# Linear attention with a mixture of experts: key sums against the raw z, weights loaded a whole expert ahead, three row buffers

## Chip, cores, metric

The kernel runs on one core of a Trainium2 chip. The metric is the time of one execution on the device in microseconds, as the median of several runs. The engines are PE (TensorE, matmul), PEld (its weight loads, a queue of its own), DVE (VectorE), ACT (ScalarE), POOL (GpSimd) and SP (SyncE, which here only issues DMAs).

## What is computed

Two layers over x of 4096 tokens with 256 channels. Linear attention with 8 heads of 32, then a mixture of 8 experts, of which each token uses 2.

```python
z = layernorm(x)
q, k, v = z @ Wq + bq, z @ Wk + bk, z @ Wv + bv          # each as 8 heads of 32
Q, K = elu(q) + 1, elu(k) + 1
KV = einsum('nshd,nshv->nhdv', K, v / L)
Z = 1 / (einsum('nlhd,nhd->nlh', Q, K.sum(axis=1)) + EPS)
x = x + einsum('nlhd,nhdv,nlh->nlhv', Q, KV, Z) * L
z = layernorm(x)
p = softmax(z @ gate_w.T)                                 # 8 experts, the 2 best, scores made to sum to 1
h = relu(z @ w1[e].T + b1[e])                             # 1024 hidden
x = x + sum over the 2 experts of score * (h @ w2[e].T + b2[e])
```

## The kernel before

Each engine has its own program; they meet only in counting semaphores. Tokens are worked on in 8 groups (NG) of 4 tiles (GT) of 128. There are three stages.

**Stage 1** runs over the groups in slots. DVE's `slot1` normalises group g into `z` while it finishes the keys of group g-1; PE turns z into `zT` (`turn`, L1083), ACT copies that out of PSUM (`zt_copy`), and PE then projects k and v of a tile in one product of 512 columns (`proj`, L1102). DVE adds the bias and copies both to SBUF (L712), ACT takes exp and relu of k (L493, L496), DVE forms phi(K) = min(exp, 1) + relu (`k_fin`, L718), and PE adds phi(K)^T [v, 1] of each head half into a PSUM bank (`add_kv`, L1109, 132 columns). q is projected already turned (`q_chunk`, L1118), made positive (`q_fin`) and stored to DRAM.

Beside it the expert weights are split into two float16 halves, in 16 pieces of 1 MB (w1 and w2 of each expert). One piece a slot: DMA into `stage` (two places), ACT squares and sums it (`w_square`, 128 x 2048, L473 and L476), PE adds over the partitions (`piece_sum`, L1073), DVE makes a power-of-two scale in five small steps (`w_scale`), ACT rounds to the high half (`round_piece`, L459, L462), DVE forms the low half (`low_half`, L655, L658). Pieces 0 to 7 pass in stage 1, 8 to 15 in stage 2.

**Stage 2** runs over the groups again. PE forms numerators and denominators from `qt` and the block-diagonal `kv_bd` (L1153), DVE divides, adds x, takes statistics and the root (`slot2`; `den` at L823 opens a slot), ACT normalises into `rows[:, u]`, one of two row buffers (L529), PE turns, ACT copies, PE computes gate logits (L1164), DVE chooses the experts one slot later and ranks the tokens, and POOL scatters the rows to `scratch` with 8 indirect DMAs a group (L424). ACT may fill a row buffer only when the scatter that read it is done.

**Stage 3** takes 32 double and 8 single tiles of rows, sorted by expert, through both layers (L1211, L1227, L1229) and adds them to the output.

The order on each engine is given by `staged(engine, NG, [(step, lag), ...])`: slot k runs each step for group k - lag; the first four slots are written out and the rest is a loop. For PE in stage 1 the steps are project part 0 (lag 1), turn (lag 0), project part 1 (lag 1).

```python
if part == 0:
    proj(0); proj(1); piece_sum(g, u); proj(2); add_kv(0); proj(3); add_kv(1); q_chunk(0); add_kv(2)
else:
    add_kv(3); q_chunk(1)
```

## Time and profile before

| | |
|---|---|
| median of 3 runs | 695.63 us (693.1 to 696.04) |
| profiled execution, its own time | 698.67 us |
| its span | 696.6 us |
| busy in the span | PE 86%, PEld 63%, DVE 72%, ACT 47%, POOL 26% |
| mean granted TensorE clock | 0.893 of full |
| chain that ended last | PE 57%, DVE 3%, issue 3%, POOL 2%, DMA 2%, ACT 1% |
| moved by DMA | 69.08 MB, 99 GB/s over the span |

The shares are averages over stages that differ. A PE that is busy all the time is not at its peak, since the ends of matmuls are modelled; so a stretch is read by what ended the waits in it. "Idle before" names the engine or DMA whose end released the next instruction.

### The profile page before, as it was taken

The numbers are of one execution on the slowest core, as the hardware profiler recorded it, in microseconds if no ns is written. First come the engines' busy times: TensorE is split into PE (matmuls) and PEld (weight loads), VectorE is DVE, ScalarE is ACT, GpSimd is POOL, SyncE is SP. The second block draws the span as 40 slices with busy tenths as digits, with TensorE's granted clock in tenths as the row PEclk, the third lists the DMA queues.
The fourth block names the chain that finished last, engine by engine and source line by source line (L and its number), as shares of the span: only waits on it lengthen the run. The fifth ranks groups of instructions, "written<-read, shape, count | busy, mean of one in ns | idle before, by whom it ended". The sixth has DMA issues, their size and how long they took to land.

```text
span 696.6 us, 15757 instructions
## 1 busy us (share of the span) xinstructions
PE 600.8 (86%) x4213; PEld 441.3 (63%) x4214; DVE 500.3 (72%) x1346; ACT 329.7 (47%) x595; POOL 180.4 (26%) x152
## 2 busy tenths in 40 slices
PE   6999999582847333899999999999999999998993
PEld 5555555471836321677777777777777777776772
DVE  5899997687688962657677676776767767676762
ACT  2677777252554421444454444544445444444441
POOL 1000000017365553013223132231322313223212
PEclk9999999655555555899999999999999999999998
DMA  8334525458486426123233232232322322223100
GB/s 284 127 121 156 202 96 181 165 200 276 167 264 229 171 89 227 34 50 47 48 46 58 51 46 48 42 57 51 46 48 45 58 50 38 32 42 42 26 5 1
DMA packets 30276, 69.08 MB, mean 99 GB/s; under 512 B 5408, under 2 KB 16672, under 8 KB 28064
## 3 DMA queue, kind: packets, MB, share of 16 engines
q1 hardware_dynamic: 16800, 51.31, 22.0%
q0 software_dynamic: 13440, 17.32, 13.9%
q8 instruction: 18, 0.29, 0.2%
q14 instruction: 18, 0.15, 0.1%
HBM read 41.53 MB, written 28.13 MB: 100 GB/s over the span
## 4 chain that ended last, share of the span: by engine, by line
PE 57%; DVE 3%; issue 3%; POOL 2%; DMA 2%; ACT 1%; DVEq 0%; SPq 0%; POOLq 0%; ACTq 0%
PE ps L1211 27%; PE ps L1227 17%; PE ps L1229 9%; PE ps L1241 2%; POOL rows_by_expert L424 2%; DMA out<-y,meta 1%; DMA rows_by_expert<-rows,idx 1%; PE ps L1164 1%; DMA rin<-rows_by_expert 0%; ACT zin L563 0%; DVE yv L993 0%; DVE yu L990 0%; DVE hx L1005 0%; PE ps L1083 0%; ACT y L594 0%
## 5 line engine op out<-in xcount | busy, mean ns | idle before, releaser
L1211 PE MATMUL ps<-zin,w_split 128*128 128x256 f16 (+1 forms) x1920 | 205.3, 265 | 4.1 <-ACT zin L563 3.9
L1211 PEld LDWEIGHTS ps<-zin,w_split 128*128 x1920 | 176.5, 99 | 28.6 <-issue 5.7
L442 POOL DMA_INDIRECT out<-y,meta x72 | 112.3, 1559 | 310.1 <-ACT y L594 300.3
L1227 PE MATMUL ps<-w_split,hhi 128*128 x576 | 173.5, 379 | 1.8 <-DVE yv L993 1.3
L555 ACT ACTIVATE hhi<-hx 128x512 f16<-128x512 f32 (+1 forms) x160 | 93.3, 587 | 125.2 <-DVE hx L1005 124.6
L1005 DVE SCALAR_TENSOR_TENSOR hx<-ps,l_scale,b_scaled 128x512 f32<-128x512 f32 (+1 forms) x160 | 107.7, 693 | 17.7 <-issue 8.8
L424 POOL DMA_INDIRECT rows_by_expert<-rows,idx x64 | 66.0, 1031 | 199.9 <-DVE idx L906 182.2
L1229 PE MATMUL ps<-w_split,hlo 128*128 x576 | 115.2, 273 | 0.0
L1012 DVE SCALAR_TENSOR_TENSOR hlo<-hx,hhi 128x512 f16<-128x512 f32 (+1 forms) x160 | 101.5, 634 | 6.9 <-ACT hhi L555 0.6
L1229 PEld LDWEIGHTS ps<-w_split,hlo 128*128 128x128 f16 x576 | 56.4, 98 | 61.0
L594 ACT ACTIVATE y<-yv,meta 128x256 f32<-128x256 f32 x72 | 36.6, 508 | 97.6 <-DVE yv L993 93.1
L990 DVE SCALAR_TENSOR_TENSOR yu<-ps,y_scale,b_sb 128x256 f32<-128x256 f32 x72 | 34.6, 480 | 51.7 <-PE ps L1229 51.7
L1030 DVE TENSOR_TENSOR zsplit<-rin,zsplit 128x512 f16<-128x512 f32 (+1 forms) x40 | 25.6, 639 | 57.3 <-ACT zsplit L573 57.3
L1227 PEld LDWEIGHTS ps<-w_split,hhi 128*128 128x128 f16 x576 | 55.0, 98 | 14.2 <-issue 2.3
L1102 PE MATMUL ps<-wkv_sb,zT 128*128 128x512 f32 x128 | 60.9, 609 | 3.0 <-DVE kv L712 1.7
L1102 PEld LDWEIGHTS ps<-wkv_sb,zT 128*128 128x128 f32 x128 | 23.4, 194 | 26.0 <-issue 24.2
L563 ACT ACTIVATE zin<-ps 128x1024 f16<-128x1024 f16 (+1 forms) x40 | 36.8, 920 | 1.5 <-PE ps L1241 1.5
L1083 PE MATMUL ps<-ident,rows 128*128 128x128 f32 x64 | 14.9, 402 | 25.5 <-ACT rows L529 25.5
L993 DVE SCALAR_TENSOR_TENSOR yv<-ps,y_scale,yu 128x256 f32<-128x256 f32 x72 | 34.8, 484 | 2.6
L1164 PE MATMUL ps<-gw_sb,zT 128*128 128x8 f32 x128 | 28.5, 361 | 9.4 <-ACT zT L537 9.4
L1164 PEld LDWEIGHTS ps<-gw_sb,zT 128*128 128x128 f32 x128 | 27.8, 329 | 12.3 <-issue 6.3
L1153 PE MATMUL ps<-kv_blockdiag,qt_ring 128*128 128x132 f32 x128 | 30.4, 431 | 5.1 <-DVE b1bound L791 3.8
(154 smaller groups left out, 643.4 us busy)
## 6 DMA issues: line engine op xcount, KB each, us to landing
w_stage<-w SPq DMA_DIRECT2D x16, 1024.0 KB, 5.0
rin<-rows_by_expert SPq DMA_DIRECT2D x32, 272.0 KB, 2.7
x_ring<-x SPq DMA_DIRECT2D x16, 512.0 KB, 3.8
q_transposed<-qt_ring SPq DMA_DIRECT2D x8, 512.0 KB, 3.3
qt_ring<-q_transposed SPq DMA_DIRECT2D x8, 512.0 KB, 5.6
out<-x SPq DMA_DIRECT2D x8, 512.0 KB, 6.4
out<-y,meta POOLq DMA_INDIRECT x72, 3.8
rows_by_expert<-pad_rows SPq DMA_DIRECT2D x8, 136.0 KB, 1.8
```

The lines of the kernel that those rows point to most:

```text
L424: g.indirect_dma_start(out=scratch, out_offset=bass.IndirectOffsetOnAxis(ap=idx[:, u, k, j:j + 1], axis=0), in_=rows[:, u, j], in_offset=N ...
L442: g.indirect_dma_start(out=out, out_offset=bass.IndirectOffsetOnAxis(ap=meta[:, u, h, E:E + 1], axis=0), in_=y[:, u % 2, h], in_offset=Non ...
L555: a.activation(hhi[:, u % 2, 2 * k:2 * k + 2, 0:W], hx[:, k, :, 0:W], ACT.Relu).then_inc(hi_done, 1)
L563: a.activation(zin[:, u % 2, :, 0:W], ps[:, 6 + u % 2].bitcast(F16).rearrange("p (c n) -> p c n", n=TS)[:, :, 0:W], ACT.Copy).then_inc(zin ...
L594: a.activation(y[:, u % 2, h], yv[:, h], ACT.Copy, scale=meta[:, u, h].bitcast(F32)[:, dyn(e)]).then_inc(y_done, 1)
L1005: v.scalar_tensor_tensor(hx[:, k, :, 0:W], ps[:, k].rearrange("p (h n) -> p h n", h=2)[:, :, 0:W], l1_scale[:, dyn(e)], b1s[:, dyn(e), 2 * ...
L1012: v.scalar_tensor_tensor(hlo[:, u % 2, 2 * k:2 * k + 2, 0:W], hx[:, k, :, 0:W], 0.0, hhi[:, u % 2, 2 * k:2 * k + 2, 0:W], ALU.max, ALU.sub ...
L1102: ins = t.matmul(ps[:, 4 + j % 2], zT[:, u, c, j * P:(j + 1) * P], wkv_sb[:, c].rearrange("p k n -> p (k n)"), start=(c == 0), stop=(c == ...
L1164: ins = t.matmul(ps[:, 2, j * E:(j + 1) * E], zT[:, u, c, j * P:(j + 1) * P], gw_sb[:, c], start=(c == 0), stop=(c == CC - 1))
L1211: ins = t.matmul(ps[:, k, h * TS:h * TS + W], w, zin[:, u % 2, zz, 0:W], start=(n == 0), stop=(n == 3 * CC - 1))
L1227: t.matmul(ps[:, 4 + h], hhi[:, u % 2, c, h * P:(h + 1) * P], both, start=(c == 0), stop=False)
L1229: ins = t.matmul(ps[:, 4 + h, C:2 * C], hlo[:, u % 2, c, h * P:(h + 1) * P], high, start=False, stop=(c == HC - 1))
```

## The change

1. v is no longer projected in stage 1. Instead PE sums M = phi(K)^T [z, 1] over all tokens (two banks, 257 columns), and after the last group M is copied out, turned and multiplied once by Wv; the bias of v enters through the sum of phi(K). The bias of k (plus 1) enters PSUM as a bf16 product of ones with three parts of it, and phi(K) is min(exp(k+1-1), 1) max (k+1), read from PSUM: no bias add and no relu.
2. Raw weights of expert e are loaded into the place of expert e+1's split weights (the last into `stage`), two pieces a slot, and need no wait. Pieces are taken in batches, one scale chain a batch: `[0] [1,2] [3] [4,5] [6] [7,8] [9] [10,11] | [12] | [13,14,15]`. The eight batches ahead of the first bar (12 pieces) are squared in stage 1, piece 12 between the stages, 13 to 15 are squared in stage 2 and their low halves formed after the tables.
3. There are three row and index buffers (BACK) and three `scattered` semaphores.
4. The sums of the weights lie in PSUM bank 0, which the turns use too, so `turn` waits for the first scale step of a batch. z has two buffers. The loops over groups are written out.

```diff
+def written_out(n, steps):
+    for k in range(n + max(lag for _, lag in steps)):
+        for f, lag in steps:
+            if lag <= k < n + lag:
+                f((k - lag) // 2, (k - lag) % 2)
...
+    BACK = 3
...
+    BATCHES = [[0], [1, 2], [3], [4, 5], [6], [7, 8], [9], [10, 11], [12], [13, 14, 15]]
...
+        def raw(n):
+            e, kind = n // 2 + 1, n % 2
+            if e == E:
+                return stage[:, kind]
+            if kind == 0:
+                return w1s[:, e].rearrange("p a m n -> p (a m n)").bitcast(F32)
+            return w2s[:, e].rearrange("p h a c -> p (h a c)").bitcast(F32)
+        m_in = z[:, 0, 0:CC]
+        m_turned = z[:, 0, CC:2 * CC, 0:C]
+        ksum = kexp[0:1, 0]
...
+                    for n in range(2 * (2 * i + u) - 1, 2 * (2 * i + u) + 1):
+                        load_w(n)
...
-            staged(sp, NG, [(load_x, 0), (load_w1, 1), (store_q, 3)])
+            written_out(NG, [(load_x, 0), (store_q, 3)])
...
             def k_tile(i, u, j):
                 n = GT * (2 * i + u) + j
-                act.wait_ge(kv_biased, n + 1)
+                act.wait_ge(kv_psum, n + 1)
                 if not early(n, 2):
                     act.wait_ge(k_done, n - 1)
-                kin = kv[:, j, 0:NH, 0:D]
-                a.activation(kexp[:, j % 2].rearrange("p (h d) -> p h d", h=NH), kin, ACT.Exp).then_inc(k_act, 1)
-                if not early(n, GT):
-                    act.wait_ge(kv_sum, n - GT + 1)
-                a.activation(kf[:, j].rearrange("p (h d) -> p h d", h=NH), kin, ACT.Relu).then_inc(k_act, 1)
+                a.activation(kexp[:, j % 2], ps[:, KBANK[j % 2], 0:C], ACT.Exp, bias=neg1[:]).then_inc(k_act, 1)
...
             def kq_side(i, u):
+                b = 2 * i + u
                 k_tile(i, u, 0)
                 k_tile(i, u, 1)
+                q_chunk(i, u, 0)
                 k_tile(i, u, 2)
-                round_piece(i, 2 * i + u, u)
+                round_piece(BATCHES[b][0])
                 k_tile(i, u, 3)
-                q_chunk(i, u, 0)
+            def rest(i, u):
+                b = 2 * i + u
+                if b == NG - 1:
+                    act.wait_ge(kv_sum, GT * NG)
+                    a.activation(m_in[:, 0], ps[:, MBANK[0], 0:C + 1], ACT.Copy).then_inc(m_sb, 1)
+                    act.wait_ge(mt_psum, 1)
+                    a.activation(m_turned[:], ps[:, KBANK[0]].rearrange("p (c n) -> p c n", n=C), ACT.Copy).then_inc(mt_sb, 1)
+                for n in BATCHES[b][1:]:
+                    if b < NG - 1:
+                        round_piece(n)
+                q_chunk(i, u, 1)
...
+            written_out(NG, [(kq_side, 1), (zt_copy, 0), (rest, 1), (lambda i, u: squares(2 * i + u), 0)])
+            act.wait_ge(kv_all, 2)
+            for h in range(HB):
+                a.activation(kv_bd[h * D:(h + 1) * D, 1, h * VW:(h + 1) * VW],
+                             ps[h * D:(h + 1) * D, MBANK[1], h * VW:(h + 1) * VW], ACT.Copy).then_inc(kvbd, 1)
+            for n in BATCHES[NG - 1][1:]:
+                round_piece(n)
+            squares(NG)
+            for n in BATCHES[NG]:
+                round_piece(n)
...
             def normalise2(i, u):
                 g = 2 * i + u
                 act.wait_ge(rstd2, (RSTEPS + 1) * (g + 1))
-                if not early(i, 1):
-                    act.wait_ge(scattered[u], 16 * 2 * GT * i)
+                if not early(g, BACK):
+                    act.wait_ge(scattered[g % BACK], SCATTERS * (g // BACK))
...
+                def k_fin(j):
                     if kv_on:
                         n = GT * b + j
-                        dve.wait_ge(kv_psum, n + 1)
-                        if not early(b, 1):
+                        dve.wait_ge(k_act, n + 1)
+                        if n >= GT:
                             dve.wait_ge(kv_sum, n - GT + 1)
...
-                bias(0)
+                k_fin(0)
                 if norm:
                     dve.wait_ge(aggr1, GT * (g + 1))
                 for k in range(3):
                     root(r, k, 1.0)
-                k_fin(0)
-                bias(1)
+                k_fin(1)
                 for k in range(3, 7):
                     root(r, k, 1.0)
                     if kv_on:
-                        w_scale(w, ib, b, ub, k - 3)
+                        w_scale(w, b, k - 3)
                 if kv_on:
-                    w_scale(w, ib, b, ub, 4)
-                bias(2)
-                k_fin(1)
+                    w_scale(w, b, 4)
                 for k in range(7, RSTEPS):
                     root(r, k, 1.0)
                 if norm:
                     dve.wait_ge(rstd1, RSTEPS * (g + 1))
-                    if not early(g, 1):
-                        dve.wait_ge(zt_psum, g)
-                    normalise(z, xr[:, u], 0, z1)
-                    normalise(z, xr[:, u], 1, z1)
-                bias(3)
+                    if g >= 2:
+                        dve.wait_ge(kv_sum, GT * (g - 1))
+                        dve.wait_ge(zt_psum, g - 1)
+                    normalise(z[:, u], xr[:, u], 0, z1)
+                    normalise(z[:, u], xr[:, u], 1, z1)
                 k_fin(2)
                 if norm:
-                    normalise(z, xr[:, u], 2, z1)
-                    normalise(z, xr[:, u], 3, z1)
+                    normalise(z[:, u], xr[:, u], 2, z1)
+                    normalise(z[:, u], xr[:, u], 3, z1)
                 k_fin(3)
-                if kv_on:
-                    low_half(ib, b, ub)
+                if kv_on and norm:
+                    low_half(BATCHES[b][0])
                     q_fin(b, ub, 0)
+                    for n in BATCHES[b][1:]:
+                        low_half(n)
             v.memset(ends[:], 0.0)
...
             dve.wait_ge(kv_sum, GT * NG)
-            for f in range(CC):
-                for h in range(HB):
-                    v.tensor_copy(kv_bd[h * D:(h + 1) * D, f, h * VW:(h + 1) * VW],
-                                  ps[h * D:(h + 1) * D, 2, f * NHC + h * VW:f * NHC + (h + 1) * VW]).then_inc(kvbd, 1)
+            v.tensor_copy(m_in[:, 1], ps[:, MBANK[1], 0:C + 1]).then_inc(m_sb, 1)
+            low_half(BATCHES[NG - 1][0])
+            dve.wait_ge(mt_psum, 1)
+            v.tensor_copy(ksum, ps[0:1, KBANK[1], 0:C]).then_inc(mt_sb, 1)
+            q_fin(NG - 1, (NG - 1) % 2, 0)
+            w, _ = chain(wscale_s, 4 * NG)
+            dve.wait_ge(kv_all, 1)
+            for h in range(HB):
+                v.tensor_copy(kv_bd[h * D:(h + 1) * D, 0, h * VW:(h + 1) * VW],
+                              ps[h * D:(h + 1) * D, MBANK[0], h * VW:(h + 1) * VW]).then_inc(kvbd, 1)
             dve.wait_ge(b1_all, 1)
             v.tensor_copy(b1bound[:], b1sum).then_inc(b1_read, 1)
+            q_fin(NG - 1, (NG - 1) % 2, 1)
+            for n in BATCHES[NG - 1][1:]:
+                low_half(n)
+            for k in range(5):
+                w_scale(w, NG, k)
+            for n in BATCHES[NG]:
+                low_half(n)
...
                 def proj(j):
                     n = GT * g + j
-                    if not early(n, 2):
-                        pe.wait_ge(kv_biased, n - 1)
+                    if n >= 2:
+                        pe.wait_ge(k_done, n - 1)
+                    t.matmul(ps[:, KBANK[j % 2], 0:C], ones_b[:], kbias[:], start=True, stop=False)
+                    if j == 0:
+                        pe.wait_ge(zt_sb, g + 1)
                     for c in range(CC):
-                        ins = t.matmul(ps[:, 4 + j % 2], zT[:, u, c, j * P:(j + 1) * P],
-                                       wkv_sb[:, c].rearrange("p k n -> p (k n)"), start=(c == 0), stop=(c == CC - 1))
+                        ins = t.matmul(ps[:, KBANK[j % 2], 0:C], zT[:, u, c, j * P:(j + 1) * P],
+                                       wkv_sb[:, c, 0], start=False, stop=(c == CC - 1))
                     ins.then_inc(kv_psum, 1)
                 def add_kv(j):
-                    pe.wait_ge(k_done, GT * g + j + 1)
+                    n = GT * g + j
+                    pe.wait_ge(k_done, n + 1)
                     for f in range(CC):
-                        ins = t.matmul(ps[:, 2, f * NHC:(f + 1) * NHC], kf[:, j, f * P:(f + 1) * P],
-                                       kv[:, j, NH + f * HB:NH + (f + 1) * HB].rearrange("p h w -> p (h w)"),
-                                       start=False, stop=(tail and j == GT - 1 and f == CC - 1))
+                        ins = t.matmul(ps[:, MBANK[f], 0:C + 1], kf[:, j, f * P:(f + 1) * P], z[:, u, j],
+                                       start=(n == 0), stop=(n == GT * NG - 1))
                     ins.then_inc(kv_sum, 1)
...
                 if part == 0:
                     proj(0)
                     proj(1)
-                    piece_sum(g, u)
+                    q_chunk(0)
+                    batch_sum(g)
+                    add_kv(0)
                     proj(2)
-                    add_kv(0)
+                    add_kv(1)
                     proj(3)
-                    add_kv(1)
-                    q_chunk(0)
                     add_kv(2)
                 else:
                     add_kv(3)
+                    if g == NG - 1:
+                        turn_sums()
                     q_chunk(1)
-            staged(pe, NG, [(lambda i, u: project(i, u, 0), 1), (lambda i, u: turn(z, i, u, z1, zt_sb, zt_psum), 0),
-                            (lambda i, u: project(i, u, 1), 1)])
...
+            pe.wait_ge(mt_sb, 2)
+            for f in range(CC):
+                t.matmul(ps[:, MBANK[f], 0:NHC], ksum[:, f * P:(f + 1) * P],
+                         bv_ext[:, f * HB:(f + 1) * HB].rearrange("p h w -> p (h w)"), start=True, stop=False)
+                for c in range(CC):
+                    ins = t.matmul(ps[:, MBANK[f], 0:NHC].rearrange("p (h w) -> p h w", w=VW)[:, :, 0:D],
+                                   m_turned[:, c, f * P:(f + 1) * P],
+                                   wkv_sb[:, c, 1, f * P:(f + 1) * P].rearrange("p (h d) -> p h d", d=D),
+                                   start=False, stop=(c == CC - 1))
+                ins.then_inc(kv_all, 1)
             pe.wait_ge(h_steps, 1)
+            batch_sum(NG)
             t.matmul(b1sum, ones32[:], b1max[:], start=True, stop=True).then_inc(b1_all, 1)
```

## Rows read from the trace of the kernel before

**Rows 1.** Busy time by stretch: length, each engine, granted clock, DMA share, GB/s.

```profile
27.00:107.00 80.00, 80.00 (x304) 44.21 (x303) 74.40 (x241) 60.45 (x97) 0.00 (x0) 1.00 0.40 148
...
154.00:259.00 105.00, 55.80 (x275) 49.14 (x274) 83.02 (x381) 43.08 (x55) 58.32 (x57) 0.55 0.58 204
...
277.00:697.00 420.00, 403.61 (x3352) 304.35 (x3352) 286.76 (x503) 188.82 (x390) 112.28 (x72) 0.98 0.26 43
```

**Rows 2.** Waits from 154 to 259 us: in total, times, longest.

```profile
ACT rows L529 <- DMA rows_by_expert<-rows,idx: 23.1, 5, 9.6
...
POOL rows_by_expert L424 <- issue: 15.6, 50, 0.7
```

**Rows 3.** Timeline of stage 2: start, duration, engine, line, idle before.

```profile
144.69 0.18 DVE L617 TENSOR_REDUCE mx<-ps 128x4 f32<-128x32 f32 x1
...
152.96 0.18 DVE L823 TENSOR_SCALAR den<-ps 128x32 f32<-128x32 f32 x1
...
154.02 1.15 POOL L424 DMA_INDIRECT rows_by_expert<-rows,idx  x1 [151.15 <-DVE idx L906]
...
163.85 2.16 POOL L424 DMA_INDIRECT rows_by_expert<-rows,idx  x1 [0.31 <-issue]
...
165.77 0.18 DVE L823 TENSOR_SCALAR den<-ps 128x32 f32<-128x32 f32 x1
...
258.52 0.97 POOL L424 DMA_INDIRECT rows_by_expert<-rows,idx  x1 [3.35 <-DVE idx L906]
```

**Rows 4.** Timeline of one period of stage 1.

```profile
61.29 1.88 PE L1102 MATMUL ps<-wkv_sb,zT 128*128 128x512 f32 x4
...
65.73 1.04 PE L1083 MATMUL ps<-ident,z 128*128 128x128 f32 x8
...
68.77 3.60 PE L1102 MATMUL ps<-wkv_sb,zT 128*128 128x512 f32 x8
...
70.12 1.91 ACT L473 ACTIVATE w_split<-w_stage 128x2048 f32 x1
...
72.77 0.43 DVE L718 SCALAR_TENSOR_TENSOR kf<-kexp,kf 128x256 f32<-128x256 f32 x1 [0.46 <-ACT kf L496]
...
79.00 1.04 PE L1083 MATMUL ps<-ident,z 128*128 128x128 f32 x8
```

**Rows 5.** Timeline at the start of stage 1.

```profile
18.23 0.42 DVE L718 SCALAR_TENSOR_TENSOR kf<-kexp,kf 128x256 f32<-128x256 f32 x1 [0.30 <-ACT kf L496]
...
25.79 1.04 PE L1083 MATMUL ps<-ident,z 128*128 128x128 f32 x8
```

**Rows 6.** Busy time by stretch, two of 4 us near the start.

```profile
8.00:12.00 4.00, 2.73 (x29) 2.34 (x27) 1.82 (x7) 1.02 (x1) 0.00 (x0) 1.00 0.99 355
...
16.00:20.00 4.00, 2.50 (x4) 1.16 (x5) 3.47 (x20) 1.43 (x4) 0.00 (x0) 0.78 0.26 103
```

**Rows 7.** Groups by shape, three periods of stage 1: busy, mean ns, idle before.

```profile
L712 DVE TENSOR_TENSOR kv<-ps,bkv_sb 128x512 f32<-128x512 f32 x12 | 8.2, 680 | 0.0
...
L493 ACT ACTIVATE kexp<-kv 128x256 f32<-128x256 f32 x12 | 5.0, 415 | 6.2 <-DVE kv L712 6.2
...
L655 DVE SCALAR_TENSOR_TENSOR w_split<-w_stage,wsc,w_split 128x2048 f32 x2 | 4.7, 2350 | 0.0
...
L459 ACT ACTIVATE w_split<-w_stage,wsc 128x2048 f32 x2 | 4.0, 1988 | 0.0
```

**Rows 8.** Timeline of the transition between the stages.

```profile
105.58 1.04 PE L1083 MATMUL ps<-ident,z 128*128 128x128 f32 x8
...
118.40 1.17 PE L1109 MATMUL ps<-kv,kf 128*128 128x132 f32 x8
...
123.23 1.72 DVE L788 COPY kv_blockdiag<-ps 32x33 f32<-32x33 f32 x8
...
129.20 0.19 DVE L823 TENSOR_SCALAR den<-ps 128x32 f32<-128x32 f32 x1 [3.96 <-PE ps L1153]
```

**Rows 9.** The page's groups, all scatters.

```profile
L424 POOL DMA_INDIRECT rows_by_expert<-rows,idx x64 | 66.0, 1031 | 199.9 <-DVE idx L906 182.2
```

More of the change, by code:

```diff
@@ L92, in attention_moe @@
     RING = 4
+    BACK = 3
+    SCATTERS = 16 * 2 * GT
     VW = D + 1
@@ L242, in attention_moe @@
         x2_out = [sem("x2_out0"), sem("x2_out1")]
-        scattered = [sem("scattered0"), sem("scattered1")]
+        scattered = [sem(f"scattered{k}") for k in range(BACK)]
         rows_in = [sem(f"rows_in{u}") for u in range(RING)]
@@ L1043, in _ @@
             dve.wait_ge(wlo, 2 * NG)
-            for u in range(2):
-                dve.wait_ge(scattered[u], 16 * GT * NG)
+            for k in range(BACK):
+                dve.wait_ge(scattered[k], SCATTERS * len(range(k, NG, BACK)))
             for u in range(2):
```

321 lines of the change are left out of this document (168 added, 153 removed).

## Prediction

> **What bounds the kernel now.** I first read the busy time by stretch, to cut the span into stages. The experts, from 277 us to the end, are one block of 420 us in which PE is busy 404; in front of it stand stage 1 (projections and key/value sums, to about 107), a transition (to 129) and stage 2 (attention, gate, scatter), where no engine is full: from 154 to 259 DVE is busy 83 of 105 us, PE 56, POOL 58 [rows 1]. The change leaves the expert loop alone, so only the 277 us ahead of it count.
>
> Then the waits of that stretch: ACT's normalisation waits 23.1 us, five times, for the landing of an earlier scatter [rows 2], and turn, logits and gate stand behind it. There are two row buffers; group g cannot be normalised before group g-2 is scattered, and POOL then stands idle until g gets through turn, logits and gate. That ring, not an engine, sets the pace: the first scatters start at 154.02 and 258.52 for groups 0 and 7 [rows 3], 14.9 us a group, while eight scatters need 8 x 1.27 = 10.2 us (0.97 each [rows 3] and 15.6/50 = 0.3 of issue ahead of each [rows 2]).
>
> Then one period of stage 1, from the end of one turn of z on PE (66.77) to the next (80.04): 13.27 us [rows 4]. Neither PE nor DVE has much air in it: in 80 us of it PE is busy throughout and DVE 74.4 at granted clock 1.00, the 2.4 GHz level [rows 1]. I split it at the start of the first k_fin (72.77): A = 6.0 us from turn to k_fin, which is ACT's (second q chunk, square at 70.12, two passes over k), and B = 7.27 us from k_fin to the next turn's end, which is DVE's [rows 4].
>
> **Term 1, start-up.** B is paid first at the end of group 1's turn, 26.83; its k_fin began at 18.23 [rows 5]. Now no bias add stands ahead of the exponential, so k_fin comes after DVE's statistics of x1, about 16.8, though eight small steps prepare the bias first (about 3 us from 9.7, hidden behind the wait for x1). With the B below, 6.1, and 0.6 for the lower clock of that stretch [rows 6], the turn ends at 23.5: **-3.3**. (Bounds: 0 if the bias steps and w2's extra megabyte eat it; -4.)
>
> **Term 2, six periods of stage 1.** PE: 512 columns take (3.60 - 1.88)/4 = 0.43 us an instruction [rows 4], so 256 take 0.215. The 16 of the k and v projection (6.9) become 16 at half width (3.4) and four bf16 bias products (0.1 each); the 16 sums over 132 columns (1.8, by columns) become 16 over 257 (3.4). PE's work falls from 13.3 to about 12.0. DVE loses four bias adds, 0.68 long [rows 7] and some 0.60 on its path (the next starts before they end): -2.4. ACT loses four relus (about 0.4 each, as its exponential [rows 7]): -1.6. Against it, 12 weight pieces now pass in eight groups, not 8: each costs ACT a rounding of 1.99 [rows 7] and a square of 1.91 [rows 4] with 0.2 for its sum, and DVE 2.35 [rows 7].
> B: three bias adds leave the path (-1.8), the three first root steps move behind k_fin (+0.6): z is whole 4.9 us after k_fin starts (before 7.27 - 1.04 = 6.2). PE is later: k_fin 0.41, two sums and two projections 3.64, k_fin 2 until 4.3, third sum 0.86, turn 0.86: B = 6.04.
> A, when the batch squared is a pair: the fourth sum ahead of q chunk 1 is now 0.4 longer, squares start at 3.75, take 4.05, exponential 0.42 [rows 7]: 8.25. PE, which is through its projections and q chunk at about 6.2, waits here; behind the batch sum wait all of its sums. When it is single, ACT is ready at 6.4, but DVE has two low halves to do and comes at 6.65.
> Periods 14.3 and 12.7, three of each: 81.0 against 106.62 - 26.83 = 79.8: **+1.2**. What PE and DVE save goes into the weights that move in. Bounds: -7.8 if PE alone ruled (12.0 each); +8 if each of the three pairs costs 2.3 us more. New DMA per period is about 3 MB; at the 355 GB/s seen [rows 6] that is 9 us and hidden; x has a whole period of slack.
>
> **Term 3, transition.** Before: turn 7 ends at 106.62, the last sum at 119.57, den of group 0 starts at 129.20: 22.6 us [rows 8]. After, from turn 7's end: k_fin at 8.25; last sum 14.7 (tile 3's exponential stands behind a rounding of 1.99 on ACT). M copied out 15.2; turned on PE 16.1; DVE does low half 10 (2.35) before it copies the key sums, 18.0; product with Wv 19.65. ACT then copies its half of kv_blockdiag (four of the eight copies that took 1.72 [rows 8], 0.9), rounds piece 11 (1.99) and squares piece 12 (2.1): 24.6. On PE the batch sum of piece 12 and the b1 sum stand **ahead of the numerators**, so these start at 25.35, and everything in stage 2 is behind them. DVE: q_fin 0.6, low half 11 2.3, scales 1.0 = 29.2, round 12 2.0, low half 12 2.3: den at 33.75. **+11.2**. Bounds: +7 (short steps overlap better) to +14.
>
> **Term 4, den of group 0 to its scatter.** Before 129.20 to 154.02 = 24.8. The logits land 15.5 after den as now; from the first gate step (144.69) to den of group 2 (152.96) [rows 3] 2.35 of low half and a wait of 1.26 for the piece sum go: 21.3. **-3.5**.
>
> **Term 5, group 0's scatter to group 7's.** Before 104.5 us for seven steps. With three buffers group g waits for g-3, whose data land (10.3 + 2.4 after its start) some 5 us before ACT wants them, so this wait goes. What is late next: DVE's slot, 165.77 - 152.96 = 12.81 less 2.27 of low half = 10.5, and POOL, 7 x 1.27 + 0.97 + 0.7 between groups = 10.6. (The loops are written out now; 152.96 to 165.77 was a written-out slot already.) PE's ring of turn, copy, logits, numerators, rank is 9.9 to 10.9, and fits with 0.3 us to spare. I take 10.6 and 1.4 us in all for stretched scatters: 75.6: **-28.9**. Of stretch the present trace has 66.0 - 64 x 0.97 = 4 us [rows 9]. Bounds: 74.2 (POOL alone, -30.3); 89.7 (12.8 a slot, -14.8).
> The Trainium skill (SBUF — State Buffer, Who interferes with whom) says a DVE instruction with two SBUF inputs and a GpSimd instruction that reads SBUF exclude each other; low halves have two such inputs, and by it removing them would take the stretch too, some 1 us less; the longest scatter, 2.16 us at 163.85 [rows 3], does stand beside one.
>
> **After the last scatter.** Tables and, new, three low halves (6.9 us) on DVE, roundings on ACT; they end about 12 us after group 7's scatter starts, the rows land at 12.5 and PE needs them 6 us later still. Nothing. Turn 7 waits for the last scale step, 2 us late, behind POOL's backlog. If that cover is gone it costs 2. The 40 expert tiles: nothing.
>
> Sum: -3.3 + 1.2 + 11.2 - 3.5 - 28.9 = **-23.3 us**. The profiled execution took 698.67 (span 696.6), 3.0 above the median 695.63 of the runs; its own time would come to 675.4, the median to 672.3.
>
> **Rivals.**
> (a) As summed, 672.3: 0.60. Its own range, the bounds of terms 2, 3 and 5 taken half way, 666 to 680.
> (b) Stage 2 does not reach POOL's pace, because PE's ring or DVE's slot keeps about 12.8 us: term 5 is -14.8, total 686.4. For it: PE's granted clock is 0.55 there [rows 1] and its slack 0.3 us; against: slots already show 12.81 with a low half in them. 0.17.
> (c) Squares overlap better than my A, or PE's saving shows in full: term 2 at -7.8 gives 663.3. Against it: ACT is in order and the square stands ahead of the exponential. 0.14.
> (d) Slower than before: the clock. PE now stands 2.3 us idle in every other period; after a gap of this size at the start the granted clock was 0.78 over 16 to 20 us [rows 6], that is, the 1.2 GHz level for part of it. If it stayed at that level through stage 1, PE's 12.0 us become 24: 6 x (24 - 13.5) = +63, total 735. It decides from 23 us lost on, 3.9 a period, that is 7.8 us of each period's matmul time at the low level instead of 3.9 at the high. Against: in 80 us with short waits it never fell [rows 1]. 0.04. A dip now and then, 1 to 2 us each, lies in (a)'s range.
> The Trainium skill (TensorE: Matmul & The Clock Gate, What's actually happening) calls the low level the default, which activity releases; by it (d) needs gaps long enough to count as idle.
> (e) The change moves work without gain: (b) holds, and terms 2 and 3 stand at their upper ends: 686.4 + 6.8 + 2.8 = 696. 0.05.
>
> **Range and chances.** (a) and parts of (b) and (c): 662 to 687. A change under 0.5% (3.5 us) cannot be told from none here. Faster 0.91 (a, b, c), same 0.05 (e), slower 0.04 (d).
>
> **What would show it.** Periods between turns of z alternate 14 and 12.7, with PE idle before the batch sum in every other one; den of group 0 nine us later than now (about 138); scatter starts 10.6 to 10.8 apart, POOL with no gap over 1 us, and no wait of ACT's normalisation for a scatter; the experts' first product starting about 254. Wrong if scatters stay 13 apart, if the granted clock in stage 1 drops, or if x or weights arrive late.

## The result

The changed kernel takes 687.67 us (median of four runs, 686.52 to 689.03) against 695.84 (693.1 to 697.18) of the kernel before on the same chip: a ratio of 0.9888, with a 95% interval of 0.9853 to 0.9924. It is 1.1% faster. The forecast said 672.3 with a range of 662 to 687, so the sign is right and the size is missed: a third of the gain came, and the time lies just above the range.

The profiled execution of the changed kernel took 686.52 us, span 684.8; the forecast for it was 675.4. So 11.1 us of the miss can be looked for in the trace (11.5 of the span, less 0.4 outside it). The other 4.3 of the median's 15.4 are the two profiled executions themselves: the one of before lay 3.0 above the median that the forecast was made from, the one of after 1.2 below its own. Much of this is PE's granted clock: over 12.0 to 20.9 us it was 0.85 in the execution of before and 1.00 in the one of after, and such a start costs about 1.5 to 1.8 us (below).

Busy time by stretch of the kernel after, with the columns of [rows 1], which it answers:

```profile
27.00:107.00 80.00, 69.26 (x300) 48.84 (x299) 61.45 (x207) 60.72 (x78) 0.00 (x0) 0.98 0.48 188
107.00:129.00 22.00, 19.21 (x77) 12.43 (x75) 9.96 (x17) 12.86 (x19) 0.00 (x0) 0.92 0.40 143
...
154.00:259.00 105.00, 67.19 (x337) 56.47 (x335) 87.43 (x426) 35.69 (x55) 70.10 (x64) 0.60 0.53 182
```

PE and DVE are no longer full in stage 1 (69 and 61 of 80 us), and still the stage is not shorter: in order, every engine now waits for another. The granted clock, 1.00 before, is 0.98. In stage 2 POOL has 70.1 us of scatters where [rows 1] had 58.3 in the same stretch, in part because all 64 of them now fall into it, before 57.

The waits from 154 to 259 us answer to [rows 2]; no wait of ACT's rows for a scatter is among them, and 62 of POOL's idle times are 0.3 us at most; it waits for indices only at the start (162.7) and before group 7 (1.59):

```profile
POOL rows_by_expert L460 <- DVE idx L965: 164.3, 2, 162.7
ACT wts L594 <- DVE wts L672: 49.2, 8, 7.3
POOL rows_by_expert L460 <- issue: 18.9, 62, 0.3
```

The timeline of the transition and of stage 2 (start, duration, engine, line, idle before) answers to [rows 3] and [rows 8]:

```profile
106.89 1.04 PE L1143 MATMUL ps<-ident,z 128*128 128x128 f32 x8
...
144.67 0.19 DVE L893 TENSOR_SCALAR den<-ps 128x32 f32<-128x32 f32 x1
...
165.83 1.15 POOL L460 DMA_INDIRECT rows_by_expert<-rows,idx  x1 [162.72 <-DVE idx L965]
...
243.01 0.96 POOL L460 DMA_INDIRECT rows_by_expert<-rows,idx  x1 [1.59 <-DVE idx L965]
```

Each term of the forecast can be read off such marks:

| term | forecast | measured | miss |
|---|---|---|---|
| 1 start-up, to the end of group 1's turn (26.83, now 22.03) | -3.3 | -4.8 | -1.5 |
| 2 six periods (79.8, now 85.9) | +1.2 | +6.1 | +4.9 |
| 3 end of turn 7 to the denominators (22.6, now 36.7) | +11.2 | +14.1 | +2.9 |
| 4 denominators to first scatter (24.8, now 21.2) | -3.5 | -3.6 | -0.1 |
| 5 first scatter to group 7's (104.5, now 77.2) | -28.9 | -27.3 | +1.6 |
| 6 group 7's scatter to the end (438.1, now 441.8) | 0 | +3.7 | +3.7 |
| sum | -23.3 | -11.8 | +11.5 |

Term 2 in PE's timeline: two rows are the turns of z that open and close the period of a pair, between them what PE does after its wait for the second square. [Rows 4] has a period of before, 13.27.

```profile
49.09 1.04 PE L1143 MATMUL ps<-ident,z 128*128 128x128 f32 x8
...
58.06 0.38 PE L1133 MATMUL ps<-am,ones 128*128 128x2 f32 x2 [1.69 <-ACT dump L510]
58.88 1.13 PE L1171 MATMUL ps<-z,kf 128*128 128x257 f32 x4 [0.43 <-DVE kf L769]
59.85 0.34 PE L1159 MATMUL ps<-kbias,ones_b 128*128 128x256 bf16 x1
59.98 1.92 PE L1163 MATMUL ps<-wkv_sb,zT 128*128 128x256 f32 x4
61.69 1.85 PE L1171 MATMUL ps<-z,kf 128*128 128x257 f32 x4
63.38 0.27 PE L1159 MATMUL ps<-kbias,ones_b 128*128 128x256 bf16 x1
63.49 1.03 PE L1163 MATMUL ps<-wkv_sb,zT 128*128 128x256 f32 x4
...
65.22 1.04 PE L1143 MATMUL ps<-ident,z 128*128 128x128 f32 x8
```

The six periods are 14.51, 13.59, 16.13, 13.59, 14.49 and 13.59 us. In the long one four projections take 1.92 us and four sums 1.85; just after they take 1.03 again, which is the 1.2 and the 2.4 GHz level; the granted clock from 58.0 to 65.2 us is 0.76, and 1.00 in the period ahead of it. The fall comes behind the wait of 1.69 us (and 0.43 more behind two short products). Each single period has a wait of 1.46 us as well, and none of them is long.

Term 6 in the timeline around the last scatters (before, they took 0.97 each [rows 3, 9]; now the page's groups have 64 scatters at 1095 ns in the mean, 70.1 us in all):

```profile
249.77 2.13 POOL L460 DMA_INDIRECT rows_by_expert<-rows,idx  x1 [0.30 <-issue]
250.97 2.35 DVE L711 SCALAR_TENSOR_TENSOR w_split<-w_stage,wsc,w_split 128x2048 f16<-128x2048 f32 x1
251.17 2.00 ACT L501 ACTIVATE w_split<-w_stage,wsc 128x2048 f16<-128x2048 f32 x1 [7.30 <-issue]
252.21 1.96 POOL L460 DMA_INDIRECT rows_by_expert<-rows,idx  x1 [0.30 <-issue]
253.24 2.35 DVE L714 SCALAR_TENSOR_TENSOR w_split<-w_stage,wsc,w_split 128x2048 f16<-128x2048 f32 x1
254.47 1.96 POOL L460 DMA_INDIRECT rows_by_expert<-rows,idx  x1 [0.30 <-issue]
```

Three scatters are stretched by 3.14 us in all. The first expert product starts 22.6 us after group 7's scatter (265.64 less 243.01), 18.7 in the kernel before (277.18 less 258.52). Low halves that nobody waits for made the scatters late, on which everybody waits.

### The profile page after: what moved, and what is told of

Its sections match the earlier page's. It is cut to its first block, busy times and chain, and to the rows that moved or that the text cites. A ratio compares the mean times of both kernels' runs of the same rounds, so it can differ in the third digit from the quotient of the medians.

```text
span 684.8 us, 15183 instructions
## 1 busy us (share of the span) xinstructions
PE 591.9 (86%) x4251; PEld 449.7 (66%) x4252; DVE 482.6 (70%) x1292; ACT 321.0 (47%) x569; POOL 184.2 (27%) x154
## 4 chain that ended last, share of the span: by engine, by line
PE 57%; DVE 3%; DMA 2%; POOL 2%; issue 2%; ACT 1%; DVEq 0%; SPq 0%; ACTq 0%; POOLq 0%
PE ps L1305 28%; PE ps L1321 17%; PE ps L1323 9%; PE ps L1335 2%; POOL rows_by_expert L460 1%; DMA out<-y,meta 1%; DMA rows_by_expert<-rows,idx 1%; PE ps L1260 1%; ACT zin L618 0%; DVE yv L1053 0%; DVE yu L1050 0%; DMA rin<-rows_by_expert 0%; ACT y L649 0%; PE ps L1143 0%; POOL out L478 0%
## 5 line engine op out<-in xcount | busy, mean ns | idle before, releaser
L460 POOL DMA_INDIRECT rows_by_expert<-rows,idx x64 | 70.1, 1095 | 183.2 <-DVE idx L965 164.3
L649 ACT ACTIVATE y<-yv,meta 128x256 f32<-128x256 f32 x72 | 36.5, 508 | 97.6 <-DVE yv L1053 93.1
L1321 PEld LDWEIGHTS ps<-w_split,hhi 128*128 128x128 f16 x576 | 54.9, 98 | 14.1 <-issue 2.3
L1171 PE MATMUL ps<-z,kf 128*128 128x257 f32 x128 | 35.8, 404 | 6.3 <-DVE kf L769 6.3
L1163 PE MATMUL ps<-wkv_sb,zT 128*128 128x256 f32 x128 | 34.2, 395 | 0.0
L1260 PE MATMUL ps<-gw_sb,zT 128*128 128x8 f32 x128 | 25.4, 336 | 8.9 <-ACT zT L590 8.9
L1260 PEld LDWEIGHTS ps<-gw_sb,zT 128*128 128x128 f32 x128 | 24.7, 296 | 11.5 <-ACT zT L590 11.5
L1243 PEld LDWEIGHTS ps<-kv_blockdiag,qt_ring 128*128 128x128 f32 x128 | 27.8, 325 | 6.3 <-issue 5.9
```

The source lines that it names most:

```text
L460: g.indirect_dma_start(out=scratch, out_offset=bass.IndirectOffsetOnAxis(ap=idx[:, r, k, j:j + 1], axis=0), in_=rows[:, r, j], in_offset=N ...
L649: a.activation(y[:, u % 2, h], yv[:, h], ACT.Copy, scale=meta[:, u, h].bitcast(F32)[:, dyn(e)]).then_inc(y_done, 1)
L1243: ins = t.matmul(ps[:, 4 + j, f * NHC:(f + 1) * NHC], qt[:, u, f, j * P:(j + 1) * P], kv_bd[:, f], start=True, stop=True)
L1260: ins = t.matmul(ps[:, 2, j * E:(j + 1) * E], zT[:, u, c, j * P:(j + 1) * P], gw_sb[:, c], start=(c == 0), stop=(c == CC - 1))
L1321: t.matmul(ps[:, 4 + h], hhi[:, u % 2, c, h * P:(h + 1) * P], both, start=(c == 0), stop=False)
```

## The experiments

The edits are given in short. The theory after reading this trace: the ring of row buffers was the whole net gain, and all that the change does besides costs more than it gives, at three places: the second square of a pair ahead of the exponentials (and the clock behind it), the serial chain of piece 12 in the transition, and low halves beside scatters. The rival: the forecast's picture holds, the rest of the change is worth its 8.5 us (23.3 less the 14.8 of the buffers alone), and only small sizes were off. Medians and ratios, each against runs of the kernel before on the same chip; in us, from each trace: six periods, start of turn 7 to denominators of group 0, first scatter to group 7's, that to the first expert product.

| kernel | median | ratio, 95% | span | periods | to den. | scatters | to product |
|---|---|---|---|---|---|---|---|
| before | 695.8 | 1 | 696.6 | 79.8 | 23.6 | 104.5 | 18.7 |
| after | 687.7 | 0.9888 (0.9853 to 0.9924) | 684.8 | 85.9 | 37.8 | 77.2 | 22.6 |
| e1 before, three buffers | 682.9 | 0.9796 (0.9756 to 0.9837) | 680.7 | 79.8 | 22.4 | 90.1 | 19.2 |
| e2 after, two buffers | 700.8 | 1.0044 (1.0022 to 1.0066) | 697.4 | 87.5 | 36.5 | 90.1 | 22.4 |
| e3 one SBUF operand | 685.3 | 0.9822 (0.978 to 0.9863) | 684.5 | 87.6 | 36.5 | 77.0 | 19.4 |
| e4 piece 12 late | 679.0 | 0.9746 (0.9713 to 0.9779) | 676.9 | 85.9 | 28.7 | 77.5 | 22.3 |
| e5 PE kept busy | 684.0 | 0.9819 (0.9803 to 0.9836) | 682.9 | 84.3 | 36.5 | 76.9 | 22.4 |
| e6 rounding first | 686.6 | 0.9859 (0.9833 to 0.9884) | 685.5 | 85.3 | 36.5 | 77.0 | 23.0 |
| e7 numerators first | 685.9 | 0.985 (0.9834 to 0.9866) | 686.4 | 85.9 | 37.4 | 76.9 | 22.9 |
| e8 squares split | 677.0 | 0.9732 (0.9711 to 0.9753) | 675.2 | 80.2 | 34.3 | 77.0 | 22.6 |
| e9 = e4 and e8 | 670.5 | 0.9627 (0.9589 to 0.9664) | 667.7 | 80.2 | 25.3 | 77.6 | 22.4 |
| e10 = e9, tail held back | 669.6 | 0.9617 (0.958 to 0.9655) | 668.9 | 80.2 | 25.3 | 77.6 | 22.4 |
| e11 = e10, rounding first | 670.7 | 0.9628 (0.9591 to 0.9666) | 668.8 | 80.2 | 25.3 | 77.3 | 22.6 |
| e12 = e9, piece 11 late | 668.1 | 0.9606 (0.9587 to 0.9626) | 666.4 | 80.2 | 23.1 | 77.3 | 23.4 |

Of the changed kernel's executions some start the turn of group 1 at 21.0 to 21.3 us and others at 22.7 to 22.9. This is PE's clock: over 12.0 to 20.9 us it was 1.00 in the one of after (four projections take 1.03 us) and 0.81 in the one of e3 (1.92). The old kernel shows it too, 25.79 in the execution of before (clock 0.85) and 24.29 in that of e1 (1.00). So totals of one execution are not told apart below 2 us; the stretches are. The medians of the table come from several chips, so it is the ratios that compare.

**e1, the buffers alone in the kernel before.**

```
-rows [P, 2, ...], idx [P, 2, ...], scattered[u]
+rows [P, 3, ...], idx [P, 3, ...], scattered[g % 3]   (loops of stage 2 written out)
```

> The kernel before with a third buffer of rows, indices and scatter counts alone; its weights stay where they are, one low half (2.35 us) in every slot of stage 2. Forecast's mechanism: the wait of ACT's normalisation for a scatter goes, and DVE's slot of 12.8 us is next: 7 x 12.8 = 89.7 us from the first scatter to group 7's instead of 104.5, about -14.8 us, total 681. Rival 1: the buffers were not the limit and nothing moves: scatters stay 14.9 us apart, 696. Rival 2: the buffers alone reach POOL's pace, 10.8 to 11 us a group, total 668; then lightening the slot bought nothing.

The forecast's mechanism, nearly to the figure: 90.1 us where 89.7 were expected, and 2.0% off the whole. Stage 2 in this trace, the first scatters of groups 0 and 7 and one slot between them:

```profile
151.45 1.15 POOL L433 DMA_INDIRECT rows_by_expert<-rows,idx  x1 [148.58 <-DVE idx L915]
...
176.31 0.18 DVE L832 TENSOR_SCALAR den<-ps 128x32 f32<-128x32 f32 x1
...
178.51 2.00 POOL L433 DMA_INDIRECT rows_by_expert<-rows,idx  x1 [0.30 <-issue]
...
186.28 2.35 DVE L667 SCALAR_TENSOR_TENSOR w_split<-w_stage,wsc,w_split 128x2048 f16<-128x2048 f32 x1
...
187.19 2.28 POOL L433 DMA_INDIRECT rows_by_expert<-rows,idx  x1 [0.31 <-issue]
...
189.16 0.22 DVE L915 TENSOR_REDUCE idx<-pos 128x8 int32<-128x64 f32 x1
...
189.30 0.19 DVE L832 TENSOR_SCALAR den<-ps 128x32 f32<-128x32 f32 x1
...
190.22 0.97 POOL L433 DMA_INDIRECT rows_by_expert<-rows,idx  x1 [0.75 <-issue]
...
241.53 0.97 POOL L433 DMA_INDIRECT rows_by_expert<-rows,idx  x1 [0.30 <-issue]
```

The slot is 13.0 us, and the two scatters beside DVE's long additions fill POOL's time up to it. What follows is the main reading of this study: the kernel before with one more buffer is faster than the whole change (0.9796 against 0.9888). All the rest of the change together costs 0.0092 of the ratio, about 6.4 us (4.1 by the spans), where the forecast had it gain 8.5. That is a net. By the stretches of the two traces the rest gains 3.3 at the start, 3.8 from the denominators to the first scatter and, as the lighter slot that the third buffer makes worth something, 12.9 between the scatters; it loses 6.1 in the six periods, 15.4 in the transition and 3.5 at the tail.

The span fell by 15.9 us, more than the 14.4 of the scatters: the execution of before had lost 1.5 us to the clock at the start and 1.2 in the transition (granted clock 0.89 over it, 0.97 in e1's).

**e2, the change without its buffers.**

```
-    BACK = 3
+    BACK = 2
```

> The changed kernel with two row buffers again. Ring theory: a pass over one buffer took 2 x 14.9 = 29.8 us before; the low half (2.3) and the wait for the piece sum (1.3) left it, so 26.2 us, 13.1 us a group instead of 11.0: +14.7 us over seven groups, total 702, and the wait of ACT's normalisation for the scatter is back. Rival: with the lighter slot two buffers are enough, groups stay 11.0 apart, total 688.

The wait is back, and with it the time, though 1.6 us less than expected: 12.9 us a group.

```profile
ACT rows L582 <- DMA rows_by_expert<-rows,idx: 17.8, 6, 5.0
```

```profile
166.47 1.15 POOL L460 DMA_INDIRECT rows_by_expert<-rows,idx  x1 [163.35 <-DVE idx L965]
...
256.58 0.97 POOL L460 DMA_INDIRECT rows_by_expert<-rows,idx  x1 [2.47 <-DVE idx L965]
```

The ratio to before is 1.0044, its interval wholly above 1: without the buffer the change is slower than the kernel before, by 0.4%. The third buffer takes 14.4 us out of this stretch in the old kernel (e1) and 12.9 in the new one.

**e3, low halves with one operand in SBUF.**

```
-stt(lo, raw(n), wsc[n], hi, mult, subtract)               # 128x2048, both in SBUF
+stt(lo, ps[:, 4, 0:256] broadcast, 0.0, raw(n), mult, add)  # n = 13, 14, 15
```

> The changed kernel, with the low halves of pieces 13 to 15 made of the raw weights alone: same size, same place, same engine, but the second operand is a broadcast of PSUM times zero, so only one operand lies in SBUF (these three low halves are not the reference's). Theory A (the last three scatters were stretched from 0.97 to 2.13, 1.96 and 1.96 us because DVE's instruction with two SBUF inputs shuts POOL out): the scatters take 0.97 us, group 7's scatter to the first expert product falls from 22.6 to about 19.4 us, total 687.7 - 3.2 = 684.5. Theory B (it is the load of any long DVE or ACT instruction, or the DMA traffic): they stay near 2 us and the total stays at 687.7.

This kernel leaves out the low halves of pieces 13 to 15 (the raw weights stand in their place), so it shows the time alone. Theory A, clearly. DVE's instructions are as long (2.29 instead of 2.35) and at the same place, and the scatters beside them are untouched:

```profile
250.65 2.29 DVE L716 SCALAR_TENSOR_TENSOR w_split<-ps,w_split 128x2048 f16<-128x2048 f32 x1
...
251.72 0.97 POOL L460 DMA_INDIRECT rows_by_expert<-rows,idx  x1 [0.30 <-issue]
252.86 2.28 DVE L713 SCALAR_TENSOR_TENSOR w_split<-ps,w_stage 128x2048 f16<-128x2048 f32 x1
253.00 0.97 POOL L460 DMA_INDIRECT rows_by_expert<-rows,idx  x1 [0.30 <-issue]
253.05 2.00 ACT L501 ACTIVATE w_split<-w_stage,wsc 128x2048 f16<-128x2048 f32 x1 [7.24 <-issue]
254.27 0.97 POOL L460 DMA_INDIRECT rows_by_expert<-rows,idx  x1 [0.30 <-issue]
```

To the first product it is 19.4 us, as expected and 3.2 less than after; so of the 3.9 us that this stretch had grown by, 3.2 are these three instructions. The span moved less, since this execution had two long periods instead of one and began 1.7 us later. ACT's rounding stands beside a scatter here too and does nothing to it.

The Trainium skill (SBUF — State Buffer, Who interferes with whom) says that a DVE instruction with two SBUF inputs contends with a GpSimd instruction that reads SBUF, and one with a single SBUF input outside DVE's two-port modes does not. The traces agree: 1.96 to 2.13 us beside two inputs, 0.97 beside one.

**e4, piece 12 out of the transition.**

```
-BATCHES = [..., [10, 11], [12], [13, 14, 15]]
+BATCHES = [..., [10, 11], [12, 13, 14, 15]]   (no batch between the stages)
```

> The changed kernel with piece 12 taken out of the transition: it is squared, scaled and split with 13 to 15. Theory (the transition is the serial chain of piece 12: round 11, square 12, batch sum, scale, round 12, low 12, and only then the denominators of group 0): low half 11 starts at 133.1 instead of 136.8, denominators at about 136 instead of 144.7, -8.7 us; a fourth low half beside the last scatters costs +1.1; total 687.7 - 7.6 = 680. Rival: group 0 is set by something else in stage 2's start (the load of q or x, the low granted clock of PE), and less than 3 us come out: 685 or more.

37.8 us became 28.7, so 9.0 of the 14.1 that the transition had grown by were this one piece: square, sum, scale, rounding and low half, each waiting for the one before. (PE's clock fell in this transition in both executions, so they are alike in that.)

```profile
106.86 1.04 PE L1136 MATMUL ps<-ident,z 128*128 128x128 f32 x8
...
135.60 0.19 DVE L886 TENSOR_SCALAR den<-ps 128x32 f32<-128x32 f32 x1
```

Its low half costs nothing at the tail: three scatters of 2.14, 1.96 and 1.96 us as before, since the fourth low half starts at 247.10, when the last scatter (246.07 to 248.03) is half through and already stretched by the third. I had expected 1.1 us there.

**e5, PE kept busy where a pair makes it wait.**

```
 q_chunk(0)
+32 products of 128 columns into bank 1      # pairs only
 batch_sum(g)
```

> The changed kernel with 32 products of 128 columns into a free bank between q chunk 0 and the batch sum of every pair, where PE stands idle for 1.69 us; nothing else moves. Theory A: the pair periods of 16.1 us (against 14.5) come of a fall of the granted clock after just this idle stretch: all pair periods are now 14.5 and the projections behind the batch sum take 1.03 and not 1.9 us; one to two such periods an execution, so 1.6 to 3.2 us less, total about 685.5, with less scatter between runs. Theory B: the clock falls for another reason (the load of the products themselves): periods of 16.1 stay, total 687.7.

```profile
58.05 1.95 PE L1120 MATMUL ps<-ones,tri 128*128 128x128 f16 x32
...
61.79 1.03 PE L1163 MATMUL ps<-wkv_sb,zT 128*128 128x256 f32 x4
62.66 1.03 PE L1171 MATMUL ps<-z,kf 128*128 128x257 f32 x4
```

Theory A. The periods are 14.50, 14.52 and 14.49 for pairs, and the granted clock from 27 to 129 us is 1.00. Over the six traces with PE's idle stretch (after, e2, e3, e4, e6, e7), 9 of 18 pair periods are 16.1 us and 9 are 14.5; with the stretch filled (e5, 3 periods) or broken up into waits of at most 0.4 us (e8 to e12, 15 periods) none of 18 is long. The transition's own pair shows the same: its stretch to the denominators is 36.5 us where the clock stayed up (e2, e3, e5, e6) and 37.4 to 37.8 where it fell (e7, after). By the stretches of this trace the useless products are worth 2.9 us, of which 1.6 are the long period and 1.3 the transition. The ratio is 0.7% under after's; against e7, which was run on the same chip and shortens no stretch by more than 0.4 us, it is 0.3%, or 2.2 us, which is near what the stretches say.

The Trainium skill (TensorE: Matmul & The Clock Gate, What's actually happening) says that throttled is the default and activity releases it, and that the moment of the change differs from run to run. The traces agree as far as they go: after, e2, e3, e4 and e7 have the same stage 1, and the long pair periods are the second, the first two, the first and third, the first, and the second.

**e6, the second rounding ahead of the copy of z transposed.**

```
 kq_side: ... round_piece(first); k_tile(3)
+         round_piece(second)
 zt_copy
-round_piece(second)
 q_chunk(1)
```

> The changed kernel with ACT's rounding of a pair's second piece ahead of the copy of z transposed instead of behind it. Theory A (single periods are 13.6 and not the 12.7 forecast because DVE's second low half waits 0.9 us for that rounding, which stands behind the copy): DVE's wait goes and single periods fall to 12.7: -2.7 us in all, total 685. Theory B: the copy comes 0.7 us later, with it q chunk 1, square and k passes on ACT, and the period stays at 13.6: total 687.7.

In the trace of after, DVE's second low half stands behind that rounding:

```profile
69.24 2.35 DVE L714 SCALAR_TENSOR_TENSOR w_split<-w_split,wsc 128x2048 f16<-128x2048 f32 x1 [0.89 <-ACT w_split L501]
```

The result lies between the two theories: single periods fell from 13.59 to 12.99, 12.59 and 13.02, 2.2 us in all, so the late rounding was most of what made them longer than forecast. Two of three pair periods were long in this execution, and the median (0.9859) can't be told from after's.

**e7, numerators ahead of the batch sum.**

```
-batch_sum(NG); b1 sum; wait; numerators(0)
+numerators(0); batch_sum(NG); b1 sum; wait
```

> The changed kernel with the batch sum of piece 12 and the b1 sum behind the numerators of group 0 on PE instead of ahead of them. The forecast called this order the thing that everything in stage 2 stands behind. Theory A (it is): numerators start at 131 instead of 136.3 and the denominators of group 0 come up to 5 us earlier, total 683. Theory B (DVE's and ACT's serial chain of piece 12 alone sets the denominators): numerators start at 131, the denominators stay at 144.7, total 687.7.

```profile
132.95 3.39 PE L1240 MATMUL ps<-kv_blockdiag,qt_ring 128*128 128x132 f32 x16 [0.97 <-issue]
136.82 0.38 PE L1133 MATMUL ps<-am,ones 128*128 128x1 f32 x2 [0.48 <-ACT dump L510]
...
147.20 2.10 PE L1240 MATMUL ps<-kv_blockdiag,qt_ring 128*128 128x132 f32 x8 [9.77 <-DVE x L886]
```

Theory B. The numerators start 5.1 us earlier after turn 7 (132.95 - 108.66 = 24.3 against 136.34 - 106.89 = 29.4), and the denominators come 37.4 instead of 37.8 us after it. What the forecast had printed in bold, the sums ahead of the numerators, sets nothing.

**e8, the second square of a pair behind two exponentials.**

```
-squares: both; k_tile(0); k_tile(1)
+squares: first; k_tile(0); k_tile(1); square(second)
+(batch sum behind proj(2), scale steps behind normalise 0 and 1, rounding behind k_tile 3)
```

> The changed kernel with the second square of a pair behind the exponentials of k tiles 0 and 1 (ahead of them before), its batch sum behind the third projection on PE, its scale steps behind the first two normalisations on DVE, and k tile 3 ahead of the rounding. Theory A (a pair costs what its second square, 2.1 us, puts ahead of the exponentials, and PE's idle stretch there brings the clock down): pair periods fall from 14.5 or 16.1 to about 12.9, single ones grow by at most 0.8 (rounding and copy later), den of group 0 comes 4 to 6 us earlier, total about 683. Theory B: the scale, rounding and low half now come late and take back the same time, total 687.7.

```profile
47.88 1.04 PE L1153 MATMUL ps<-ident,z 128*128 128x128 f32 x8
...
60.99 1.04 PE L1153 MATMUL ps<-ident,z 128*128 128x128 f32 x8
...
66.40 1.88 PE L1189 MATMUL ps<-zT,wq_sb 128*128 128x512 f32 x4
68.12 0.34 PE L1143 MATMUL ps<-am,ones 128*128 128x1 f32 x2
69.95 1.13 PE L1181 MATMUL ps<-z,kf 128*128 128x257 f32 x4 [1.49 <-DVE kf L775]
```

Pair periods are 13.1 us, single ones 13.6 as before; no long one. With the transition's own pair, denominators come 9.1 us earlier than after (135.60 against 144.67), more than I had expected. A pair period is now shorter than a single one. The edit moves four things at once; that the square is the one that counts is argued from ACT's order and PE's wait for it, and was not shown apart from the other three.

**e9 to e12, the two together, and three further edits.**

```
e9:  e4 + e8
e10: e9 + low halves 12 to 15 wait until POOL has issued its last scatter; 15 behind the first split of rows
e11: e10 + the edit of e6
e12: e9 + BATCHES = [..., [9], [10], [11, 12, 13, 14, 15]]
```

> The changed kernel with both edits: the second square of a pair behind two exponentials, and piece 12 out of the transition. Theory: they act on different stretches and add. Turn 7 starts at 101.3 as with the split squares alone (106.9 without), the denominators of group 0 come 26 to 28 us after it (28.7 with piece 12 late alone, 34.3 with the split alone), so at about 128 instead of 144.7: total about 669. Rival: the two shorten the same wait (DVE's low halves of the transition), and not more than the larger of them is left over: 677.

> The version with both edits, and the four last low halves held back until POOL has issued its last scatter; three of them stand ahead of the first rows' split on DVE and the fourth behind it. Theory A (each low half beside a scatter costs POOL about 1 us, and DVE has 4 us of slack before the rows land): no scatter of group 7 over 1.25 us, rows land 3 us earlier, their split waits 1 to 2 us for DVE, first product 20.5 to 21.5 us after group 7's scatter starts instead of 22.5: -1 to -2 us. Theory B: the low halves end too late and hold the first product up by what the scatters gave: 0.

> As the run before, with ACT's second rounding ahead of the copy of z transposed. Theory A: single periods lose 0.6 to 1.0 us as they did alone: -2 to -3 us, total about 665. Theory B: with the first rounding already later in a pair, the copy of z transposed is now the late one, pair periods give back what single ones win: 0.

> The version with split squares and piece 12 late, with piece 11 moved out of the transition as well: five pieces are squared in stage 2 and split behind the tables. Theory: in the run before, ACT's rounding of piece 11 (2.0 us) and DVE's low half of it (2.35) stand ahead of the denominators of group 0 (126.56), while its numerators were complete at 124.1; now PE's numerators release them: -2.4 us, and the fifth low half ends at about the time the rows land (it has some 4 us of slack there), so total about 668, ratio to before about 0.959. Rival: the fifth low half ends too late and holds the first product up by as much: no change, 0.963.

The two edits add in their stretches (e9, 0.9627; denominators 25.3 us after turn 7, a little better than expected). e10 tells nothing of its theories: the count that it waits for, raised on POOL's queue behind the last scatter, had risen by 233.26 us, when the first low half started, while the last three scatters started at 234.25, 236.75 and 239.03. They took 2.20, 1.97 and 1.96 us, as ever.

e11 changed no period (13.1 and 13.6 as in e10), which is theory B's total, but what is won and lost lies within the single periods: PE's wait of 1.49 us for phi(K) falls to 1.01, and a new one of 0.28 for the copy of z transposed, now late, stands ahead of it. What sets the single period beside these two stays open. In e12 the denominators are released by the numerators, 124.24, 2.3 us earlier than in e9, and the transition is back at what it was before the change (23.1, before 23.6):

```profile
122.09 2.04 PE L1248 MATMUL ps<-kv_blockdiag,qt_ring 128*128 128x132 f32 x16 [0.84 <-DVE b1bound L860]
...
124.24 0.19 DVE L896 TENSOR_SCALAR den<-ps 128x32 f32<-128x32 f32 x1 [1.95 <-PE ps L1248]
```

The fifth low half gives 1.0 us of it back at the tail (23.4 to the first product). By its ratio e12 can't be told from e9; the stretches show it 1.3 us shorter. e12 beats both kernels, with 0.9606 (0.9587 to 0.9626): 3.9% under before, 2.9% under the change as it was made.

## Why the forecast was right and wrong

**Right: the ring.** That the two row buffers set stage 2's pace, that the light slot then lets POOL set it at nearly 11 us a group, and that the slot with its low half stands at 12.8 to 13, is what the traces of after, e1 and e2 show. Rival (b) is out (77.2 us, not 89.7), and so are (c) (no period near 12.0) and (e). Rival (d) did not happen as priced, but its mechanism did, and with it one of the forecast's own signs of being wrong: the granted clock in stage 1 dropped, from 1.00 to 0.98.

**Wrong: term 6, "Nothing".** +3.7. The step asked who needs the three low halves, and when, and found nobody in time. It didn't ask what runs beside them: the last scatters, which are on the path. The evidence was in my own text, a scatter of 2.16 us beside a low half [rows 3]; I spent it on term 5 alone. e3 shows it to be the two SBUF operands: 3.2 of the 3.7 us. The rule of the Trainium skill (SBUF — State Buffer, Who interferes with whom) that a DVE instruction with two SBUF inputs contends with a GpSimd instruction that reads SBUF went to term 5 alone as well.

**Wrong: term 2, +4.9.** Pair periods of 14.5 were forecast at 14.3, fine. Single ones came at 13.6 instead of 12.7 (+2.7): the step let DVE do two low halves one after the other, but the second needs a rounding that stands behind the copy of z transposed on ACT, 0.9 us late (e6). And a pair period of 16.1 (+1.8): the "dip now and then" that the text left to the range without putting its mean into the sum. Against (d) I had held that the clock never fell in 80 us "with short waits" [rows 1]; but those waits weren't the one that the change made, which term 2 itself had put at over 2 us. e5 and e8 to e12 show that the fall goes with that wait, half of the time; for e5 alone, three periods and a transition without a fall could still be chance, one in sixteen.

**Wrong: term 3, +2.9, and its reason.** Of it 1.3 is the clock behind the fourth pair's wait (e5, and the three traces in which it did not fall); the other 1.6 is spread over a serial chain. From the end of turn 7, the last sum ended after 16.5 us (forecast 14.7, and here the clock's part lies), the product with Wv after 22.3 (19.65) and the numerators began after 28.4 (25.35). More important is that the step named the wrong member. Moving the sums behind the numerators does nothing (e7); taking piece 12 away gives 9.0 us (e4).

**Term 5, +1.6.** Two errors nearly cancel here, so its closeness is partly luck. The stretch of the 56 scatters was 4.5 us (58.8 us of scatters less 56 x 0.97) where 1.4 had been allowed, +3.1. POOL stood 0.3 us between groups and not 0.7, -2.4 over six groups, and 1.59 ahead of group 7, +0.9. **Term 1** gave 1.5 more than forecast by the table, but that compares a start at granted clock 0.85 with one at 1.00. Like with like it is 25.79 against 22.8, or 24.29 against 20.99: -3.0 to -3.3, as forecast. Its parts were not tested.

Two small sums of the forecast are off: z is whole 5.0 us after k_fin, not 4.9, by its own terms, and the denominators come at 33.55 and not 33.75. Neither changes the account.

**The step behind the steps.** The forecast summed the change as a whole and never priced its parts against each other. From its own bounds, the buffers alone give 14.8 and the rest 8.5; measured, the buffers give 14.4 in their stretch, and the rest takes 4.1 by the spans. A term of +11.2 for the transition should have raised the question whether the pieces that cause it belong there at all: e12 moves two of them behind the tables for 1 us.

What stays open: why e7 and e6, which trace by trace change little up to the denominators, have medians 1.8 and 1.1 us under after's (the intervals overlap); which of e8's four moves gives how much; and how far the tail could be cleared, since e10's edit did not take hold.

## What to carry to other kernels

Price each part of a bundled change on its own, and run the cheapest part alone: here one more buffer beat the whole. Work that nobody waits for is free only if nothing on the path runs beside it on a shared resource, and only if it doesn't open an idle stretch on PE. In a prologue, put a long optional instruction behind the short one that other engines wait for, and put serial chains of several engines where there is slack for their whole length.

## What the runs showed of the hardware

- A DVE instruction of 2.3 us with both operands in SBUF stretches an indirect scatter of 0.97 us to between 1.96 and 2.82 (after, e1); with one operand in PSUM, it stays at 0.97 (e3). An addition of 1.22 us with both operands in SBUF stretches it to 2.00 (e1).
- An idle stretch of 1.69 us on PE (0.43 more behind two short products) in dense fp32 work was followed by the 1.2 GHz level in 9 of 18 periods, at 1.6 us each; filled with 32 small products, in none of 3 (e5).
- A count raised by POOL's queue behind its indirect scatters is no sign that they have been processed: it had risen by 233.26 us, and the last scatter started at 239.03 (e10).
